# State-space stage: the scale-and-add of a finished slice moved and cut in quarters, edge operations spread over slots

## The chip, the cores and the metric

The kernel runs on one core of a Trainium2 chip. The metric is the device time of one execution in microseconds. Engines are named as in the profile: PE (matmul), PEld (its weight load), DVE (VectorE), ACT (ScalarE), POOL (GpSimd), SP (the engine that issues most DMAs).

## The reference, cut to what matters

A batch of 2 x 2048 tokens of 256 features goes through two layers: gated linear attention with a feed-forward part and routed experts, then a state-space (Mamba-2) part and a second routed-expert part. The change lies in the state-space part, which for each sequence computes

```python
xn = _rms(x, norm_w)
z, xc, B, C, dt = jnp.split(xn @ in_proj_w.T, [D_INNER, 2 * D_INNER, 2 * D_INNER + gn, 2 * D_INNER + 2 * gn], axis=-1)
...
conv_out = conv_b[None, :, None] + sum((conv_w[None, :, k, None] * xp[:, :, k:k + s] for k in range(D_CONV)))
xc = jax.nn.silu(conv_out)
...
h = dA * h + B_t[..., :, None] * x_t[..., None, :]
y_t = jnp.einsum('bhnp,bhn->bhp', h, C_t) + D_param[None, :, None] * x_t
...
y = _rms(y, inner_norm_w)
y = y * jax.nn.silu(z)
return x + (y @ out_proj_w.T) * RES_MULT
```

D_INNER is 3072 (48 heads of 64), the state has 128 rows, the convolution 4 taps. The inner norm divides by the root of the mean square of y over all 3072 channels, one factor for each token; since it is the same for every channel, the kernel multiplies it in after the output projection.

## The kernel before, in words

The stages follow one another: attention with the feed-forward part (to about 805 us), experts and the front of the second layer (to about 1860 us), and the state-space stage `ssm` to the end. The change is in `ssm` (lines 2177 to 2640); one line of the first stage changes too (L1108, which scales the output projection's weights on DVE once for each of 24 channel tiles).

`ssm` works in the layout channels x tokens. A slice is 512 tokens (TS); there are G = 8 of them, four for each sequence. A slice passes through NCT = 24 channel tiles of 128; a unit g is one tile of one slice, N = 192 units in all. Every engine runs the same loop `for k in BEATS`, one beat for each unit, with the steps of several units in it (software pipelining); a slot is the beat's place in its slice, t = k % 24. The order on each engine is written out by hand, and engines wait for each other by counting semaphores (`done(engine, name, g)` waits until step `name` of unit g is done).

For unit g, in order of the data: PE `project` X and Z (L59 to L61, into one bank each); ACT `convolve` copies the X bank's last three columns to halo (L2408) and starts the convolution cv (L2410); DVE `convolve` adds the three columns that come from the tokens before this slice (cv<-cv,edge, L2549) and three taps (L2554); ACT `gate` (tanh of Z, L2416) and `tanh` (L2432); DVE `gate` and `silu` (L2560, L2565, giving xs); PE `turn` (L2376) and ACT `tokens` (L2447) give x_tok. For the part inside a chunk of 128 tokens ACT makes decays: `differences` (Relu, L2424, 2 x 4 operations) and `decays` (Exp of 128x1024, L2441); POOL multiplies them by the scores (`decayed`, mm, L2482) and makes xd (`to_end`, L2489); PE does `scores`, `update` (bank UPD) and `from_state`; DVE `scan` (L2587), `own_tokens` (L2594, t2) and `state_part` (L2601, t1). Three units later POOL adds y = t1 + t2 (L2499), multiplies by the gate (yz, L2503) and sums the squares that ACT makes (L2437) into y2 (L2513). PE `project_out` (L2359) adds yz times the output weights over the 24 tiles into two banks OUT.

At the change of slice there is extra work:
- `mean_square` on PE (L2367) sums y2 over the channels into bank XT, the bank that `turn` uses; it stands in the beat k with k - 4 the last unit of a slice (slot 3 of the next slice).
- `inverse_norm` on ACT (L2452 Ln, L2454 Exp), in that beat between `differences(k, 1)` and `decays(k)`. Ln needs another function table than the rest, so a table load stands ahead of each of the two.
- `evacuate` on DVE (L2606) multiplies the OUT banks by that factor into proj, at the start of the next beat (slot 4), and `add` (L2612) adds proj to acc at the end of that beat, after `state_part`.
- `edges` on DVE prepares the three columns for half of the 24 tiles, five short operations in a row (L2535, 2536, 2537, 2539, 2541) between `silu` and `scan`: in slot 13 for the next slice's first half, in slot 1 for this slice's second half.
- SP's `keep` writes acc out and `sums` loads the next, both in slot 8; weights are fetched two units ahead into rings of R = 3.

Of the kernel before, what the change touches and what calls it, by code (L numbers as in the profile page):

```python
# [5 lines left out]
F32 = mybir.dt.float32  # L6
# [7 lines left out]
P = 128  # L14
# [213 lines left out]
def layer0(nc, pool, bank, xT, gla_w, gla_wo, ffn0, m_dram, ffn_dram, wi_dram, wo_dram, acc_dram, moe0, rows_dram,  # L228
# [11 lines left out]
    with ExitStack() as own:  # L240
# [112 lines left out]
        with nc.Block(no_gpsimd_drain=True) as block:  # L353
# [544 lines left out]
            def _(dve):  # L898
# [200 lines left out]
                def scale_out(n):  # L1099
                    if n is None or n < NT - 1:  # L1100
                        return
                    if n == NT - 1:
                        done(dve, "low", n - 1)
                        dve.memset(s_raw[:], 0.0).then_inc(ph["s_zero"], 1)
                        return
                    split_in(dve, n)
                    split_kept(dve, n - 1)
                    dve.tensor_scalar(s_out[:, 2 * MP_IN:2 * MP_IN + MP_OUT], s_raw[:, MP_IN:MP_VEC],  # L1108
                                      s_raw[:, MP_VEC + 6:MP_VEC + 7], 0.5, ALU.mult, ALU.mult).then_inc(ph["s_wo"], 1)
# [1067 lines left out]
def ssm(nc, pool, bank, m_dram, wi_dram, wo_dram, a_drams, ea_drams, dec_dram, acc_dram, f_dram, outT, st, col):  # L2177
# [3 lines left out]
    with ExitStack() as own:  # L2181
# [12 lines left out]
        taps = sb("taps", [P, NCT, 5])  # L2194
        halo, edge = sb("halo", [P, NCT, 3]), sb("edge", [P, NCT, 3])
        edge1, edge2 = sb("edge1", [P, NCT, 2]), sb("edge2", [P, NCT, 1])
# [9 lines left out]
        yz = sb("yz", [P, 2, TS])  # L2206
        y2, yr = sb("y2", [P, TS]), sb("yr", [P, TS])
        proj = sb("proj", [P, KD, TS])
# [27 lines left out]

        BEATS = range(N + 6)
        LAST = NCT - 1

        with nc.Block(no_gpsimd_drain=True) as block:  # L2240

            @block.sync
            def _(sp):
# [34 lines left out]
                def keep(s):  # L2278
                    done(sp, "sum", s)
                    sp.dma_start(outT[s // NS, :, :, step(s)], acc[:]).then_inc(ph["kept"], 16)  # L2280
# [12 lines left out]
                for k in range(-1, N + 1):  # L2293
                    if has(k + 2):
                        weights_in(k + 2)
                        log_decay(k + 2)
                    if has(k + 1):
                        since_start(k + 1)
                    if has(k - 1):
                        weights_out(k - 1)  # L2300
                    s, t = k // NCT, k % NCT
                    if t == 4 and s + 1 < G:
                        inputs(s + 1)
                        decays(s + 1)
                    if t == 8 and 0 < s:
                        keep(s - 1)
                    if t == 8 and has(k):
                        sums(s)
                    if k == (NS - 1) * NCT + 4:
                        start()  # L2310
# [4 lines left out]
            def _(pe):  # L2315
# [20 lines left out]
                def update(g):  # L2336
                    done(pe, "xd", g)
                    done(pe, "state", g - 1, NJ)
                    for j in range(NJ):
                        i = pe.matmul(bank[:, UPD, chunk(j)], b_tok[:, g // NCT * NJ + j, :], xd[:, j, :],  # L2340
                                      start=True, stop=True)
# [10 lines left out]
                def project_out(g):  # L2352
# [3 lines left out]
                    if t == 0:  # L2356
                        done(pe, "evac", s - 1)
                    for m in range(KD):
# [3 lines left out]

                def mean_square(s):
                    done(pe, "y2", s * NCT + LAST)
                    done(pe, "x_tok", min(s * NCT + LAST + 3, N - 1))
                    done(pe, "xs", min(s * NCT + LAST + 4, N - 1))
                    pe.matmul(bank[:, XT, :], col("mean_di"), y2[:], start=True, stop=True).then_inc(ph["yms"], 1)  # L2367

                def turn(g):
                    done(pe, "xs", g)  # L2370
                    done(pe, "x_tok", g - 1)
                    s, t = g // NCT, g % NCT
                    if t >= 3:
                        done(pe, "yr_ln", s - 1)
                    for j in range(NJ):
# [3 lines left out]
                for k in BEATS:  # L2379
                    if has(k):  # L2380
                        landed(pe, "wi", k)
                        done(pe, "tap", k - 1, NR)
                        project(k, X, 1, "xp")
                        done(pe, "zs", k - 1)
                        project(k, Z, 0, "zp")
# [5 lines left out]
                    if has(k - 2):  # L2391
                        from_state(k - 2)
                    e = k - 4
                    if has(e) and e % NCT == LAST:
                        mean_square(e // NCT)
                    if has(k - 4):
# [5 lines left out]
            def _(act):  # L2402
# [40 lines left out]
                def tokens(g):  # L2443
# [3 lines left out]
                    act.activation(x_tok[:].rearrange("p j c -> p (j c)"), bank[:, XT, :], ACT.Copy).then_inc(ph["x_tok"], 1)  # L2447

                def inverse_norm(s):
                    done(act, "yms", s)  # L2450
                    done(act, "evac", s - 1)
                    act.activation(yr[:], bank[:, XT, :], ACT.Ln, bias=col("eps5")).then_inc(ph["yr_ln"], 1)  # L2452
                    done(act, "yr_ln", s)
# [4 lines left out]
                act.wait_ge(ph["taps"], 1)  # L2458
                for k in BEATS:
                    if has(k):  # L2460
                        convolve(k)
                        gate(k)
                        differences(k, 0)
                        tanh(k)
                    if has(k - 3):
                        square(k - 3)
                    if has(k):
                        differences(k, 1)
                    e = k - 4
                    if has(e) and e % NCT == LAST:  # L2470
                        inverse_norm(e // NCT)
                    if has(k):
                        decays(k)
# [3 lines left out]
            def _(pl):  # L2477
# [27 lines left out]
                def squares(g):  # L2505
# [3 lines left out]
                    if t == 0:  # L2509
                        done(pl, "yms", s - 1)  # L2510
                        pl.tensor_copy(y2[:], ys[:]).then_inc(ph["y2"], 1)
                    else:
                        pl.tensor_tensor(y2[:], y2[:], ys[:], ALU.add).then_inc(ph["y2"], 1)  # L2513

# [9 lines left out]
            def _(dve):  # L2524
                def edges(s, half):

                    ts = slice(half * HALF, (half + 1) * HALF)
                    n = 5 * (2 * s + half)
                    src = halo[:, ts, :] if s % NS else vec[:, ts, 8:11]
                    if s % NS:  # L2530
                        done(dve, "halo", (s - 1) * NCT + half * HALF + HALF - 1)

                    def tap(k, width):
                        return taps[:, ts, k:k + 1].broadcast_to([P, HALF, width])
                    dve.tensor_tensor(edge[:, ts, :], src, tap(0, 3), ALU.mult).then_inc(ph["edge_op"], 1)  # L2535
                    dve.tensor_tensor(edge1[:, ts, :], src[:, :, 1:3], tap(1, 2), ALU.mult).then_inc(ph["edge_op"], 1)
                    dve.tensor_tensor(edge2[:, ts, :], src[:, :, 2:3], tap(2, 1), ALU.mult).then_inc(ph["edge_op"], 1)
                    dve.wait_ge(ph["edge_op"], n + 3)
                    dve.tensor_tensor(edge[:, ts, 0:2], edge[:, ts, 0:2], edge1[:, ts, :], ALU.add).then_inc(ph["edge_op"], 1)
                    dve.wait_ge(ph["edge_op"], n + 4)  # L2540
                    i = dve.tensor_tensor(edge[:, ts, 0:1], edge[:, ts, 0:1], edge2[:, ts, :], ALU.add)
                    i.then_inc(ph["edge_op"], 1)
                    dve.wait_ge(ph["edge_op"], n + 5)
                    dve.sem_inc(ph["edge"], 1)

                def convolve(g):
                    t = g % NCT
                    done(dve, "c0", g)
                    dve.tensor_tensor(cv[:, 0:3], cv[:, 0:3], edge[:, t, :], ALU.add).then_inc(ph["tap"], 1)  # L2549
                    for k in range(NR - 1):  # L2550
# [51 lines left out]

                def evacuate(s):
                    done(dve, "out", s * NCT + LAST)
                    done(dve, "yr", s)
                    dve.tensor_tensor(proj[:], bank[:, OUT:OUT + KD, :], yr[:].unsqueeze(1).broadcast_to([P, KD, TS]), ALU.mult)\  # L2606
                        .then_inc(ph["evac"], 1)

                def add(s):
                    done(dve, "evac", s)  # L2610
                    done(dve, "acc", s, 16)
                    dve.tensor_tensor(acc[:], acc[:], proj[:], ALU.add).then_inc(ph["sum"], 1)  # L2612

                dve.wait_ge(ph["taps"], 1)
                edges(0, 0)
                edges(0, 1)
                dve.wait_ge(ph["init"], 16)
                for k in BEATS:
                    e = k - 5
                    if has(e) and e % NCT == LAST:  # L2620
                        evacuate(e // NCT)
                    if has(k):
# [3 lines left out]
                    s, t = k // NCT, k % NCT  # L2626
                    if t == HALF + 1 and s + 1 < G:
                        edges(s + 1, 0)
                    if t == 1 and 0 < s < G:
                        edges(s, 1)  # L2630
                    if has(k - 1):
                        scan(k - 1)
                        own_tokens(k - 1)
                    if has(k - 2):
                        state_part(k - 2)
                    if has(e) and e % NCT == LAST:
                        add(e // NCT)
        ph.clear()
# [106 lines left out]
```

## Time and profile before

| what | value |
|---|---|
| median of 3 runs | 3530.08 us (3525.43 to 3531.92) |
| the profiled execution, its own time | 3529.03 us |
| its span, first to last instruction | 3527.2 us |
| busy: PE / DVE / ACT / POOL | 2864.8 / 2347.1 / 1967.0 / 1822.8 us |
| mean granted clock of PE | 0.884 of full speed |

The span is what the views below show; the profiled execution's own time lies 1.8 us above it and 1.05 us below the median of the runs. In a timeline each line is a start (us from the span's start), a duration (us), the engine, the source line, the operation, its output<-inputs with their shapes and how often it stands in a row; in brackets the time that the engine idled ahead of it and what ended that. A duration contains the time in which an operation that has begun waits for its data, so the same operation can appear with several lengths.

### The profile page before, as it was taken

The numbers are of one execution on the slowest core, as the hardware profiler recorded it, in microseconds if no ns is written. First come the engines' busy times: TensorE is split into PE (matmuls) and PEld (weight loads), VectorE is DVE, ScalarE is ACT, GpSimd is POOL, SyncE is SP. The second block draws the span as 40 slices with busy tenths as digits, with TensorE's granted clock in tenths as the row PEclk, the third lists the DMA queues.
The fourth block names the chain that finished last, engine by engine and source line by source line (L and its number), as shares of the span: only waits on it lengthen the run. The fifth ranks groups of instructions, "written<-read, shape, count | busy, mean of one in ns | idle before, by whom it ended". The sixth has DMA issues, their size and how long they took to land. (4 is left out here: it accounts for less than half of the span.)

```text
span 3527.2 us, 55467 instructions
## 1 busy us (share of the span) xinstructions
PE 2864.8 (81%) x16828; PEld 2106.9 (60%) x16828; DVE 2347.1 (67%) x5175; ACT 1967.0 (56%) x4355; POOL 1822.8 (52%) x1365
## 2 busy tenths in 40 slices
PE   5688898887548856618756999999999999999998
PEld 2355565665338734417735767767676776767675
DVE  3356556555345446634536888888888888888886
ACT  3233333432234434424435777777777777777776
POOL 2212112116300043412334888888888888888887
PEclk7678888997769966758868999999999999999999
DMA  3244343445643273354647656666665656556563
GB/s 132 62 136 145 125 149 115 157 141 177 186 101 102 95 252 103 110 120 149 186 151 203 175 178 190 181 188 174 194 186 168 201 168 196 173 177 191 167 186 107
DMA packets 309966, 555.59 MB, mean 158 GB/s; under 512 B 47920, under 2 KB 158768, under 8 KB 309552
## 3 DMA queue, kind: packets, MB, share of 16 engines
q1 hardware_dynamic: 295856, 514.28, 48.1%
q0 software_dynamic: 13824, 37.77, 3.4%
q8 instruction: 146, 2.39, 0.3%
q14 instruction: 140, 1.15, 0.1%
HBM read 435.25 MB, written 116.66 MB: 156 GB/s over the span
## 5 line engine op out<-in xcount | busy, mean ns | idle before, releaser
L2482 POOL TENSOR_TENSOR mm<-mt,cb 128x1024 f32<-128x1024 f32 x192 | 461.9, 2406 | 243.5 <-ACT mt L2441 243.5
L2424 ACT ACTIVATE mt<-a_wide,a_tok 128x128 f32<-128x128 f32 x1536 | 485.9, 388 | 13.8 <-POOL mm L2482 12.7
L2554 DVE SCALAR_TENSOR_TENSOR cv<-bank,taps,cv 128x509 f32<-128x509 f32 (+2 forms) x576 | 428.6, 744 | 13.7
L2359 PE MATMUL bank<-yz,wo 128*128 128x512 f32 x768 | 362.9, 595 | 0.0
L59 PE MATMUL bank<-f,wi 128*128 128x512 f32 x768 | 321.1, 418 | 12.0 <-DMA wi<-ssm_wi_split 12.0
L61 PE MATMUL bank<-f,wi 128*128 128x512 f32 x768 | 304.6, 397 | 0.0
L60 PE MATMUL bank<-f,wi 128*128 128x512 f32 x768 | 304.2, 396 | 0.0
L865 POOL TENSOR_TENSOR l_s_out<-l_s_raw,l_s_out 128x512 fp32r<-128x512 f32 (+1 forms) x33 | 47.6, 1443 | 427.5 <-DVE l_s_out L1108 338.6
L2332 PE MATMUL bank<-mm,x_tok 128*64 128x128 f32 x3072 | 211.0, 280 | 63.7 <-POOL mm L2482 43.1
L2503 POOL TENSOR_TENSOR yz<-y,zs 128x512 f32<-128x512 f32 x192 | 245.4, 1278 | 15.1
L2332 PEld LDWEIGHTS bank<-mm,x_tok 128*64 128x64 f32 x3072 | 164.9, 137 | 147.2 <-POOL mm L2482 146.5
L2499 POOL TENSOR_TENSOR y<-t 128x512 f32<-128x512 f32 x192 | 245.3, 1278 | 2.8 <-DVE t L2601 2.5
L2513 POOL TENSOR_TENSOR y<-y,ys 128x512 f32<-128x512 f32 x184 | 234.4, 1274 | 19.1 <-ACT ys L2437 19.1
L1712 POOL DMA_INDIRECT fr_ring<-expert_scratch,disp_place x64 | 67.0, 1047 | 327.2 <-POOLq L79 308.8
L2549 DVE TENSOR_TENSOR cv<-cv,edge 128x3 f32<-128x3 f32 x192 | 133.4, 695 | 145.5 <-ACT cv L2410 136.7
L2340 PE MATMUL bank<-xd,b_tok 128*128 128x128 f32 x1536 | 224.3, 290 | 5.3 <-POOL xd L2489 5.3
L2340 PEld LDWEIGHTS bank<-xd,b_tok 128*128 128x128 f32 x1536 | 187.4, 192 | 38.8 <-POOL xd L2489 35.9
L2489 POOL TENSOR_TENSOR xd<-x_tok,w_tok 128x512 f32<-128x512 f32 x192 | 209.1, 1089 | 0.0
L2441 ACT ACTIVATE mt<-mt 128x1024 f32<-128x1024 f32 x192 | 203.4, 1059 | 5.9
L2432 ACT ACTIVATE bank<-cv 128x512 f32<-128x512 f32 x192 | 115.6, 602 | 153.2 <-DVE cv L2554 153.2
L2587 DVE SCALAR_TENSOR_TENSOR part<-part,dec,bank 128x64 f32<-128x64 f32 x768 | 181.5, 278 | 13.6
L2359 PEld LDWEIGHTS bank<-yz,wo 128*128 128x128 f32 x768 | 132.7, 192 | 96.4 <-issue 96.0
(442 smaller groups left out, 7628.7 us busy)
## 6 DMA issues: line engine op xcount, KB each, us to landing
wi<-ssm_wi_split SPq DMA_DIRECT2D x192, 512.0 KB
a_wide<-a_scratch SPq DMA_DIRECT2D x192, 512.0 KB, 5.9
l_fw<-ffn_split SPq DMA_DIRECT2D x72, 768.0 KB, 5.1
ea<-ea_scratch SPq DMA_DIRECT2D x384, 128.0 KB, 3.2
wo<-ssm_wo_scaled SPq DMA_DIRECT2D x192, 128.0 KB, 3.2
ssm_wi_split<-l_s_out SPq DMA_DIRECT2D x24, 512.0 KB, 2.9
sorted_scratch<-fr_zeros SPq DMA_DIRECT2D x4, 3072.0 KB
ey_x<-sorted_scratch SPq DMA_DIRECT2D x96, 128.0 KB, 2.2
```

Of the source, the lines that this page charges most:

```text
L59: pe.matmul(out, wh, xh, start=first, stop=False)
L60: pe.matmul(out, wh, xl, start=False, stop=False)
L61: return pe.matmul(out, wl, xh, start=False, stop=last)
L2332: i = pe.matmul(bank[h * PH:(h + 1) * PH, INTRA, chunk(j)], x_tok[:, j, h * PH:(h + 1) * PH], mm[:, h, chunk(j)], start=True, stop=True)
L2340: i = pe.matmul(bank[:, UPD, chunk(j)], b_tok[:, g // NCT * NJ + j, :], xd[:, j, :], start=True, stop=True)
L2359: i = pe.matmul(bank[:, OUT + m, :], wo[:, g % R, m * P:(m + 1) * P], yz[:, g % 2], start=t == 0, stop=t == LAST)
L2424: i = act.activation(mt[:, h, chunk(j)], a_wide[:, g % R, h, chunk(j)], ACT.Relu, bias=a_tok[:, s * NJ + j, 2 * t + h:2 * t + h + 1], scal ...
L2482: pl.tensor_tensor(mm[:], mt[:], cb[:, s * NJ:(s + 1) * NJ, :].rearrange("p j t -> p (j t)") .unsqueeze(1).broadcast_to([P, 2, TS]), ALU.m ...
L2499: pl.tensor_tensor(y[:], t1[:], t2[:, g % 2], ALU.add).then_inc(ph["y"], 1)
L2503: pl.tensor_tensor(yz[:, g % 2], y[:], zs[:, g % NS], ALU.mult).then_inc(ph["yz"], 1)
L2513: pl.tensor_tensor(y2[:], y2[:], ys[:], ALU.add).then_inc(ph["y2"], 1)
L2554: dve.scalar_tensor_tensor(cv[:, a:TS], bank[:, X, 0:TS - a], taps[:, t, k:k + 1], cv[:, a:TS], ALU.mult, ALU.add).then_inc(ph["tap"], 1)
```

## The change

DVE's `evacuate` goes. ACT gets an `evacuate` that copies the two OUT banks to proj, at the start of slot 4, ahead of `convolve`; `inverse_norm` follows behind `convolve` of that beat. `mean_square` moves to the same beat, between the two projections, and writes bank UPD; y2 is double buffered. DVE multiplies proj by the factor (`scale`) and adds it to acc (`add`) in quarters of 128x256, one operation at the end of each beat of slots 6 to 13: scale in the even slots, add in the odd ones; for the last slice all eight come behind the loop. The edge operations are issued one a slot (13 to 17, 1 to 5). `keep` and `sums` move from slot 8 to slot 15. L1108 writes its output as F32 in place of FP32R.

```diff
-                    dve.tensor_scalar(s_out[:, 2 * MP_IN:2 * MP_IN + MP_OUT], s_raw[:, MP_IN:MP_VEC],
+                    dve.tensor_scalar(s_out[:, 2 * MP_IN:2 * MP_IN + MP_OUT].bitcast(F32), s_raw[:, MP_IN:MP_VEC],
                                       s_raw[:, MP_VEC + 6:MP_VEC + 7], 0.5, ALU.mult, ALU.mult).then_inc(ph["s_wo"], 1)
...
-        halo, edge = sb("halo", [P, NCT, 3]), sb("edge", [P, NCT, 3])
+        halo, first = sb("halo", [P, NCT, 3]), sb("edge", [P, NCT, 3])
...
-        y2, yr = sb("y2", [P, TS]), sb("yr", [P, TS])
+        y2, yr = sb("y2", [P, 2, TS]), sb("yr", [P, TS])
+        PIECE = TS // 2
...
-        BEATS = range(N + 6)
+        BEATS = range(N + 7)
...
                 def keep(s):
-                    done(sp, "sum", s)
+                    done(sp, "sum", s, 4)
...
-                    if t == 8 and 0 < s:
+                    if t == 15 and 0 < s:
                         keep(s - 1)
-                    if t == 8 and has(k):
+                    if t == 15 and has(k):
                         sums(s)
...
                 def update(g):
                     done(pe, "xd", g)
                     done(pe, "state", g - 1, NJ)
+                    if g % NCT >= 3:
+                        done(pe, "yr_ln", g // NCT - 1)
...
-                        done(pe, "evac", s - 1)
+                        done(pe, "raw", s - 1)
...
                 def mean_square(s):
+
+                    g = min(s * NCT + LAST + 3, N - 1)
                     done(pe, "y2", s * NCT + LAST)
-                    done(pe, "x_tok", min(s * NCT + LAST + 3, N - 1))
-                    done(pe, "xs", min(s * NCT + LAST + 4, N - 1))
-                    pe.matmul(bank[:, XT, :], col("mean_di"), y2[:], start=True, stop=True).then_inc(ph["yms"], 1)
+                    done(pe, "u", g)
+                    done(pe, "state", g, NJ)
+                    pe.matmul(bank[:, UPD, :], col("mean_di"), y2[:, s % 2], start=True, stop=True).then_inc(ph["yms"], 1)
...
-                    s, t = g // NCT, g % NCT
-                    if t >= 3:
-                        done(pe, "yr_ln", s - 1)
...
                         project(k, X, 1, "xp")
+                    e = k - 5
+                    if has(e) and e % NCT == LAST:
+                        mean_square(e // NCT)
+                    if has(k):
                         done(pe, "zs", k - 1)
                         project(k, Z, 0, "zp")
...
-                    e = k - 4
-                    if has(e) and e % NCT == LAST:
-                        mean_square(e // NCT)
...
+                def evacuate(s):
+                    act.wait_ge(ph["out"], (s + 1) * NCT)
+                    done(act, "sum", s - 1, 4)
+                    act.activation(proj[:], bank[:, OUT:OUT + KD, :], ACT.Copy).then_inc(ph["raw"], 1)
+
                 def inverse_norm(s):
                     done(act, "yms", s)
-                    done(act, "evac", s - 1)
-                    act.activation(yr[:], bank[:, XT, :], ACT.Ln, bias=col("eps5")).then_inc(ph["yr_ln"], 1)
+                    done(act, "evac", s - 1, 4)
+                    act.activation(yr[:], bank[:, UPD, :], ACT.Ln, bias=col("eps5")).then_inc(ph["yr_ln"], 1)
                     done(act, "yr_ln", s)
                     act.activation(yr[:], yr[:], ACT.Exp, scale=-0.5).then_inc(ph["yr"], 1)
...
+                    e = k - 5
+                    if has(e) and e % NCT == LAST:
+                        evacuate(e // NCT)
                     if has(k):
                         convolve(k)
+                    if has(e) and e % NCT == LAST:
+                        inverse_norm(e // NCT)
+                    if has(k):
                         gate(k)
                         differences(k, 0)
                         tanh(k)
...
-                    e = k - 4
-                    if has(e) and e % NCT == LAST:
-                        inverse_norm(e // NCT)
-                    if has(k):
...
                     if t == 0:
-                        done(pl, "yms", s - 1)
-                        pl.tensor_copy(y2[:], ys[:]).then_inc(ph["y2"], 1)
+                        done(pl, "yms", s - 2)
+                        pl.tensor_copy(y2[:, s % 2], ys[:]).then_inc(ph["y2"], 1)
                     else:
-                        pl.tensor_tensor(y2[:], y2[:], ys[:], ALU.add).then_inc(ph["y2"], 1)
+                        pl.tensor_tensor(y2[:, s % 2], y2[:, s % 2], ys[:], ALU.add).then_inc(ph["y2"], 1)
...
-                def edges(s, half):
+                def edge(s, half, i):
 
                     ts = slice(half * HALF, (half + 1) * HALF)
                     n = 5 * (2 * s + half)
                     src = halo[:, ts, :] if s % NS else vec[:, ts, 8:11]
-                    if s % NS:
-                        done(dve, "halo", (s - 1) * NCT + half * HALF + HALF - 1)
 
                     def tap(k, width):
                         return taps[:, ts, k:k + 1].broadcast_to([P, HALF, width])
-                    dve.tensor_tensor(edge[:, ts, :], src, tap(0, 3), ALU.mult).then_inc(ph["edge_op"], 1)
-                    dve.tensor_tensor(edge1[:, ts, :], src[:, :, 1:3], tap(1, 2), ALU.mult).then_inc(ph["edge_op"], 1)
-                    dve.tensor_tensor(edge2[:, ts, :], src[:, :, 2:3], tap(2, 1), ALU.mult).then_inc(ph["edge_op"], 1)
-                    dve.wait_ge(ph["edge_op"], n + 3)
-                    dve.tensor_tensor(edge[:, ts, 0:2], edge[:, ts, 0:2], edge1[:, ts, :], ALU.add).then_inc(ph["edge_op"], 1)
-                    dve.wait_ge(ph["edge_op"], n + 4)
-                    i = dve.tensor_tensor(edge[:, ts, 0:1], edge[:, ts, 0:1], edge2[:, ts, :], ALU.add)
-                    i.then_inc(ph["edge_op"], 1)
-                    dve.wait_ge(ph["edge_op"], n + 5)
-                    dve.sem_inc(ph["edge"], 1)
+                    if i == 0 and s % NS:
+                        done(dve, "halo", (s - 1) * NCT + half * HALF + HALF - 1)
+                    if i < 3:
+                        o = (first, edge1, edge2)[i]
+                        dve.tensor_tensor(o[:, ts, :], src[:, :, i:3], tap(i, 3 - i), ALU.mult).then_inc(ph["edge_op"], 1)
+                    if i == 3:
+                        dve.wait_ge(ph["edge_op"], n + 3)
+                        dve.tensor_tensor(first[:, ts, 0:2], first[:, ts, 0:2], edge1[:, ts, :], ALU.add).then_inc(ph["edge_op"], 1)
+                    if i == 4:
+                        dve.wait_ge(ph["edge_op"], n + 4)
+                        dve.tensor_tensor(first[:, ts, 0:1], first[:, ts, 0:1], edge2[:, ts, :], ALU.add).then_inc(ph["edge"], 1)
+                        dve.sem_inc(ph["edge_op"], 1)
...
-                    dve.tensor_tensor(cv[:, 0:3], cv[:, 0:3], edge[:, t, :], ALU.add).then_inc(ph["tap"], 1)
+                    dve.tensor_tensor(cv[:, 0:3], cv[:, 0:3], first[:, t, :], ALU.add).then_inc(ph["tap"], 1)
...
-                def evacuate(s):
-                    done(dve, "out", s * NCT + LAST)
-                    done(dve, "yr", s)
-                    dve.tensor_tensor(proj[:], bank[:, OUT:OUT + KD, :], yr[:].unsqueeze(1).broadcast_to([P, KD, TS]), ALU.mult)\
-                        .then_inc(ph["evac"], 1)
-
-                def add(s):
-                    done(dve, "evac", s)
-                    done(dve, "acc", s, 16)
-                    dve.tensor_tensor(acc[:], acc[:], proj[:], ALU.add).then_inc(ph["sum"], 1)
+                def scale(s, i):
+
+                    m, ts = i // 2, slice(i % 2 * PIECE, (i % 2 + 1) * PIECE)
+                    dve.wait_ge(ph["raw"], s + 1)
+                    dve.wait_ge(ph["yr"], s + 1)
+                    dve.tensor_tensor(proj[:, m, ts], proj[:, m, ts], yr[:, ts], ALU.mult).then_inc(ph["evac"], 1)
+
+                def add(s, i):
+
+                    m, ts = i // 2, slice(i % 2 * PIECE, (i % 2 + 1) * PIECE)
+                    dve.wait_ge(ph["evac"], 4 * s + i + 1)
+                    dve.wait_ge(ph["acc"], 16 * (s + 1))
+                    dve.tensor_tensor(acc[:, m, ts], acc[:, m, ts], proj[:, m, ts], ALU.add).then_inc(ph["sum"], 1)
...
-                edges(0, 0)
-                edges(0, 1)
+                for i in range(10):
+                    edge(0, i // 5, i % 5)
                 dve.wait_ge(ph["init"], 16)
                 for k in BEATS:
-                    e = k - 5
-                    if has(e) and e % NCT == LAST:
-                        evacuate(e // NCT)
                     if has(k):
                         convolve(k)
                         gate(k)
                         silu(k)
                     s, t = k // NCT, k % NCT
-                    if t == HALF + 1 and s + 1 < G:
-                        edges(s + 1, 0)
-                    if t == 1 and 0 < s < G:
-                        edges(s, 1)
+                    if 0 <= t - HALF - 1 < 5 and s + 1 < G:
+                        edge(s + 1, 0, t - HALF - 1)
+                    if 0 <= t - 1 < 5 and 0 < s < G:
+                        edge(s, 1, t - 1)
                     if has(k - 1):
                         scan(k - 1)
                         own_tokens(k - 1)
                     if has(k - 2):
                         state_part(k - 2)
-                    if has(e) and e % NCT == LAST:
-                        add(e // NCT)
+                    if s and 6 <= t < 14 and s < G:
+                        (add if t % 2 else scale)(s - 1, (t - 6) // 2)
+                for i in range(4):
+                    scale(G - 1, i)
+                for i in range(4):
+                    add(G - 1, i)
```

## Rows read from the trace of the kernel before

**Rows 1.** Busy time of the engines in one slice (granted PE clock, DMA share, GB/s last)

```profile
core 0: us, PE busy (x) PEld busy (x) DVE busy (x) ACT busy (x) POOL busy (x), PEclk, DMA share, GB/s
2284.40:2488.30 203.90, 194.27 (x1251) 143.43 (x1251) 179.74 (x397) 158.85 (x365) 172.18 (x120) 1.00 0.62 182
```

**Rows 2.** Timeline of an ordinary beat, from one product mm to the next

```profile
2218.96 2.42 POOL L2482 TENSOR_TENSOR mm<-mt,cb 128x1024 f32<-128x1024 f32 x1 [0.94 <-ACT mt L2441]
...
2219.91 0.18 ACT L2408 ACTIVATE halo<-bank 128x3 f32<-128x3 f32 x1 [0.55 <-PE bank L61]
...
2220.80 0.60 DVE L2549 TENSOR_TENSOR cv<-cv,edge 128x3 f32<-128x3 f32 x1 [0.84 <-ACT cv L2410]
...
2221.32 0.60 ACT L2416 ACTIVATE tz<-bank 128x512 f32<-128x512 f32 x1 [0.55 <-PE bank L61]
...
2221.34 1.04 POOL L2489 TENSOR_TENSOR xd<-x_tok,w_tok 128x512 f32<-128x512 f32 x1
...
2223.66 0.60 ACT L2432 ACTIVATE bank<-cv 128x512 f32<-128x512 f32 x1 [0.58 <-DVE cv L2554]
...
2226.01 1.06 ACT L2441 ACTIVATE mt<-mt 128x1024 f32<-128x1024 f32 x1
...
2227.15 2.40 POOL L2482 TENSOR_TENSOR mm<-mt,cb 128x1024 f32<-128x1024 f32 x1 [0.95 <-ACT mt L2441]
```

**Rows 3.** Timeline of the beat with the inverse norm

```profile
2097.77 2.40 POOL L2482 TENSOR_TENSOR mm<-mt,cb 128x1024 f32<-128x1024 f32 x1 [0.98 <-ACT mt L2441]
...
2104.78 1.28 ACT L2452 ACT_TABLE_LOAD   x1
...
2106.08 0.69 ACT L2452 ACTIVATE yr<-bank,tab 128x512 f32<-128x512 f32 x1
...
2108.08 0.63 ACT L2454 ACTIVATE yr<-yr 128x512 f32<-128x512 f32 x1
...
2109.74 2.36 POOL L2482 TENSOR_TENSOR mm<-mt,cb 128x1024 f32<-128x1024 f32 x1 [3.95 <-ACT mt L2441]
```

**Rows 4.** Timeline of the beat with the addition to acc

```profile
2117.86 2.41 POOL L2482 TENSOR_TENSOR mm<-mt,cb 128x1024 f32<-128x1024 f32 x1 [0.94 <-ACT mt L2441]
...
2118.78 2.57 DVE L2612 TENSOR_TENSOR acc<-acc,proj 128x1024 f32<-128x1024 f32 x1
...
2120.22 2.04 POOL L2489 TENSOR_TENSOR xd<-x_tok,w_tok 128x512 f32<-128x512 f32 x1
...
2121.28 1.00 DVE L2549 TENSOR_TENSOR cv<-cv,edge 128x3 f32<-128x3 f32 x1
...
2128.03 2.38 POOL L2482 TENSOR_TENSOR mm<-mt,cb 128x1024 f32<-128x1024 f32 x1 [0.98 <-ACT mt L2441]
```

**Rows 5.** Timeline around the five edge operations of slot 13

```profile
2191.18 0.18 DVE L2535 TENSOR_TENSOR edge<-halo,taps 128x36 f32<-128x36 f32 x1
...
2191.28 1.25 DVE L2536 TENSOR_TENSOR edge<-halo,taps 128x24 f32<-128x24 f32 x1
...
2193.43 2.42 POOL L2482 TENSOR_TENSOR mm<-mt,cb 128x1024 f32<-128x1024 f32 x1 [0.93 <-ACT mt L2441]
...
2202.62 2.39 POOL L2482 TENSOR_TENSOR mm<-mt,cb 128x1024 f32<-128x1024 f32 x1 [0.99 <-ACT mt L2441]
```

**Rows 6.** All instructions of L2601 and L2606 (min/median/max ns, first and last start)

```profile
L2601 DVE TENSOR_TENSOR t<-bank,ea x192: 680/683/691, 1900.3 to 3510.3; 128x512 f32<-128x512 f32 x192
...
L2606 DVE TENSOR_TENSOR proj<-bank,yr x8: 1223/1224/1226, 2108.8 to 3520.8; 128x1024 f32<-128x1024 f32 x8
```

**Rows 7.** All instructions of L1108

```profile
L1108 DVE TENSOR_SCALAR l_s_out<-l_s_raw x24: 344/346/1130, 230.3 to 797.3; 128x256 fp32r<-128x256 f32 x24
```

**Rows 8.** Timeline of the end of the span

```profile
3514.01 1.26 POOL L2503 TENSOR_TENSOR yz<-y,zs 128x512 f32<-128x512 f32 x1
...
3516.55 1.13 PE L2367 MATMUL bank<-y,tab 128*128 128x512 f32 x2 [2.94 <-POOL y L2513]
3517.51 3.23 PE L2359 MATMUL bank<-yz,wo 128*128 128x512 f32 x4
...
3522.04 1.22 DVE L2612 TENSOR_TENSOR acc<-acc,proj 128x1024 f32<-128x1024 f32 x1
```

## The prediction

> **What bounds the kernel now.** I read first the busy time of the engines over one slice of the state-space stage, then the timeline of an ordinary beat, then the timelines of the beats that are longer than the others, last the end of the span. In one slice of 203.9 us PE is busy 194 us, DVE 180, POOL 172 and ACT 159 [rows 1]: no engine is simply full, so the reader should look for a loop through several of them.
>
> The ordinary beat shows that loop [rows 2]. POOL starts the product mm (L2482) at 2218.96 and again at 2227.15, so a beat lasts 8.19 us. While mm runs, DVE comes to its first operation of the next unit, the three-element sum cv<-cv,edge (L2549): it has two SBUF inputs, and it takes 0.60 us and ends at 2221.40, where mm ends (2221.38). Then come the taps, ACT's tanh (L2432 at 2223.66, released by the taps), the square, the four Relu operations and the Exp (L2441, 2226.01 to 2227.07), and the Exp releases the next mm. So what puts off the sum behind mm, or ACT between the taps and the Exp, lengthens the beat one for one; what fits into DVE's time ahead of the end of mm costs nothing.
>
> Three places at a change of slice are longer. ACT loads a table (1.28 us), runs Ln, loads the other table and runs Exp, 3.93 us from 2104.78 to 2108.71, and from mm to mm that beat lasts 11.97 us, 3.79 over the ordinary 8.18; the next one (2109.74 to 2117.86) is 0.06 under it [rows 3, 4]. The beat with the addition acc<-acc,proj (L2612) lasts 2128.03 - 2117.86 = 10.17, 1.99 over [rows 4]. A beat with the five edge operations lasts 2202.62 - 2193.43 = 9.19, 1.01 over [rows 5], and there are two of these for each change (slots 1 and 13). Together 3.79 - 0.06 + 1.99 + 2 x 1.01 = 7.74 us for a change, seven times: 54 us is all that the change could win inside the loop.
>
> **How DVE and POOL take turns.** This decides the sum, and the beat with the addition shows it best [rows 4]. L2612 starts at 2118.78, 0.92 us after mm, and has to wait for the end of mm (2120.27); it ends at 2121.35. POOL's next product xd, ordinarily 1.04 us [rows 2], starts at 2120.22 and takes 2.04: it waits in its turn until the addition is through. And DVE's next operation, the three-element sum, starts at 2121.28 and takes 1.00: it waits until xd ends (2122.26). They alternate, so a second DVE operation with two SBUF inputs ahead of the sum costs its own length *and* a whole xd. Products with one input in a PSUM bank don't wait: L2601, t<-bank,ea, runs in every beat while mm does and never takes over 0.69 us, and L2606, proj<-bank,yr, takes 1.22 in all eight slices [rows 6].
>
> **The change, part by part, for one change of slice.**
>
> *Edge operations, one a slot.* The two groups of five become ten single ones, in slots 13 to 17 and 1 to 5, each between silu and scan. In the old group the first operation passed in 0.18 us and the second waited 1.25 [rows 5]. A single one therefore costs DVE 0.18 if it passes and about 1.25 if it waits. DVE ordinarily reaches the end of its beat 0.92 us after mm starts and the sum gets through at the end of mm, 2.42 after [rows 2, 4]: 1.5 us of cover. Both fit in, so I take 0; without that cover it would be the 1.01 of the group of five for each. Gain 2 x 1.01 = 2.02.
>
> *Copying out and the norm on ACT.* `evacuate` adds a copy of 128x1024 out of PSUM; the trace has no such copy on ACT, the nearest row is the Exp of 128x1024 at 1.06 us [rows 2]. It stands ahead of `convolve`, where ACT idles 0.55 for the projection; the two table loads, Ln and Exp move to behind `convolve`, where ACT idles 0.55 ahead of L2416 and 0.58 ahead of the tanh [rows 2]. So 1.06 + 3.79 of new path less 1.68 of idle time that it uses up: 3.17 in place of 3.79. Ends: 2.6 (a copy of half that time) and 4.2 (no more than 0.65 of the idle time is of use). The mean-square matmul now stands between the two projections on PE, so Z's projection is late, and `update` waits for the Ln, since the two share a bank; both are covered by ACT's delay, since L2416 can't start before the new Exp is through. The double buffer y2 frees POOL's copy from waiting for the mean-square matmul, which was hidden behind the table loads: 0. The DVE product L2606 that goes lay in that same wait: 0.
>
> *Scale and sum in quarters.* In slots 6 to 13 DVE ends each beat with one operation on 128x256: four scales, four sums. The scale now reads proj from SBUF and yr from SBUF, so it is no longer like L2606 but like L2612 and L2549: two SBUF inputs. The 36 elements of L2535 take 0.18 and the 1024 of L2606 1.22 [rows 5, 6], about 1.05 ns an element, so a quarter takes 0.81 us less than the whole. Each arrives at the same point as the old addition, 0.92 after mm starts, so it waits for mm, xd waits for it, and the next sum waits for xd: 1.99 - 0.81 = 1.18 us. Nothing gives it back, as scan, t1 and the next mm all follow from the same late taps. Ends for one: 1.00 (xd's wait alone, the row of the sum [rows 4]) and 1.41 (that and the quarter's whole 0.41). Eight of them: 9.44 (8.0 to 11.3), where 1.99 stood.
>
> Here the Trainium skill speaks against the change. SBUF — State Buffer, section "SBUF: two separate sides", says that a VectorE operation with two SBUF inputs and a GpSimd operation that reads SBUF take a shared port pair as an exclusive lock for the whole instruction, the loser blocked in full. By that rule all eight quarters pay, as in my sum; had one gone by the old row of the multiplication, L2606, the four scales would be free. The trace agrees: xd 2.04 in place of 1.04.
>
> *The rest.* `keep` and `sums` (two DMA issues on SP) move from slot 8 to slot 15, behind the last quarter's slot 13; the weights are fetched up to two units ahead, as they were at slot 8, where no beat is stretched: 0. L1108 writes F32 in place of FP32R, 24 times 0.34 us [rows 7] in a stage in front; as a loss or gain at most half of each, 4 us, and DVE doesn't bound that stage: I take 0.
>
> *The end.* Before, y2 is ready at 3516.5, the mean-square matmul runs, then the last four projections, which take 3.23 us, and the addition ends at 3523.26 [rows 8]. After, the projections come first, from yz's end at 3515.27; then copy (1.06), the 3.93 of tables, Ln and Exp in line behind it, where the first load used to run ahead, and eight quarters at some 0.3 each (256 elements at 1.05 ns). With 2.3 us for the four projections (the pace of the two matmuls of the mean square, 1.13) to 3.2 that is 3524.9 to 3525.9: 1.7 to 2.6 later; I take 2.
>
> **Sum.** One change: 3.17 - 0.06 + 9.44 = 12.55 in place of 7.74, so 4.81 more; seven of them 33.7, and the end 2: 35.7 us. The profiled execution took 3529.0 us (span 3527.2), so 3564.7; its time is 1.05 under the median of the three runs, 3530.1. I predict **3565 us**. With the low ends (8.0 + 2.6) it is +20 + 1.7, 3550; with the high ends (11.3 + 4.2) +54 + 2.6, 3586.
>
> **Rivals.**
> *The sum follows the quarter directly.* If a quarter is so short that DVE's next operation is in before xd asks, each costs only what is left of it after mm and not xd: the addition ran for 1.08 us from the end of mm, a quarter would for 0.27. 8 x 0.27 + 3.17 - 0.06 = 5.3 in place of 7.74, seven times -17, and +2 at the end: 3514, **faster**. It decides whether xd starts more or less than a quarter's length after mm. For it: the quarter has only a quarter of the addition's length. Against it: xd is dispatched at the end of mm (2221.34 [rows 2]), and even the 0.18 us of L2535 let POOL in between, since L2536 waited 1.25 [rows 5]. Chance 0.09.
> *Only the sums pay.* If the scales pass like L2606, it is 4 x 1.18 + 3.17 - 0.06 = 7.8 against 7.74: +2 in all, 3531, **no change** (within 0.2%, 7 us, about what a measurement of this kernel can tell). Against it are L2549 and L2612, which are of the same form. Chance 0.05.
> *The edge operations lose their cover too.* If a waiting one (1.25) uses up the 1.5 us, with the quarters in slot 13 or after a late beat, up to ten pay 1.01: +71, 3636; half of them 3600. For it: the cover is tight. Against it: the first operation of each group passed. Chance 0.09.
> My forecast gets 0.77.
>
> **Range and chances.** The forecast's own range is 3550 to 3586, and it holds most but not all of its 0.77. To leave out no more than 2 in 10 I take it up to 3598, which takes in the milder half of the last rival, and down to 3548; the faster case and the one of no change stay outside. Faster 0.09; same 0.05; slower 0.77 + 0.09 = 0.86.
>
> **What would show it.** Right: beats of some 9.4 us from slot 6 to 13 of every slice but the first, in each a quarter that ends 0.3 after mm, an xd of about 1.3 and a three-element sum of about 1.0; one beat of about 11.3 where the tables are loaded; no long beat in the other slots, the edge operations at 0.2 to 1.3. Wrong: a three-element sum that ends right behind the quarter, with xd after it; scales that take 0.4 while mm runs; beats over 9 us in slots 14 to 17 or 1 to 3; or a table beat of over 12 us.

## The result and the profile after

The changed kernel takes 3561.22 us (median of 10 runs, 3553.42 to 3568.86) where the kernel before took 3528.92 beside it: a ratio of 1.0092, 95% interval 1.0076 to 1.0108, so it is slower by 32.3 us. The profiled execution has a span of 3556.8 us. The ratios here and below leave out two executions that took far longer than the others of their kernel (7120.2 us of the kernel before, 6153.8 of the variant with the quarters behind scan).

The stages ahead of the state-space stage are the same but for some us from execution to execution: the first product mm starts between 1871 and 1885 us in all the profiled executions told of here. So the stage is read from its first mm to its last, which frees the numbers of that. It is 3499.26 - 1883.21 = 1616.05 us before and 3526.85 - 1879.38 = 1647.47 after: +31.4. Behind the last mm, to the end of the last addition, 24.00 became 25.94: +1.94.

The busy times of a slice, which answer to [rows 1]; the columns are the same:

```profile
2284.49:2492.89 208.40, 194.89 (x1251) 142.75 (x1251) 188.18 (x403) 159.70 (x366) 172.87 (x121) 1.00 0.58 178
```

The slice is 4.5 us longer, and DVE is busy for 8.4 us more although it has little more to compute: an operation that waits for its turn counts as busy. In what follows PSUM is the memory of the banks that the matmuls write, and SBUF holds all other tiles. The timeline of the beats with the quarters of slots 6 and 7, against [rows 2, 4]:

```profile
2127.95 2.42 POOL L2492 TENSOR_TENSOR mm<-mt,cb 128x1024 f32<-128x1024 f32 x1 [0.94 <-ACT mt L2444]
...
2128.88 1.77 DVE L2618 TENSOR_TENSOR proj<-proj,yr 128x256 f32<-128x256 f32 x1
...
2130.30 1.25 POOL L2499 TENSOR_TENSOR xd<-x_tok,w_tok 128x512 f32<-128x512 f32 x1
...
2130.57 1.00 DVE L2559 TENSOR_TENSOR cv<-cv,edge 128x3 f32<-128x3 f32 x1
...
2137.33 2.38 POOL L2492 TENSOR_TENSOR mm<-mt,cb 128x1024 f32<-128x1024 f32 x1 [0.98 <-ACT mt L2444]
...
2138.24 1.75 DVE L2625 TENSOR_TENSOR acc<-acc,proj 128x256 f32<-128x256 f32 x1
...
2139.68 1.22 POOL L2499 TENSOR_TENSOR xd<-x_tok,w_tok 128x512 f32<-128x512 f32 x1
...
2139.92 1.00 DVE L2559 TENSOR_TENSOR cv<-cv,edge 128x3 f32<-128x3 f32 x1
```

The scale starts 0.93 us after mm, waits for its end (2130.37) and ends at 2130.65; xd is 0.2 longer than its 1.04; the three-element sum waits for xd's end (2131.55). This beat lasts 2137.33 - 2127.95 = 9.38 us, and the eight of a slice 9.33 to 9.38, in all seven slices. The beat with the tables, against [rows 3]:

```profile
2100.62 2.40 POOL L2492 TENSOR_TENSOR mm<-mt,cb 128x1024 f32<-128x1024 f32 x1 [1.60 <-ACT mt L2444]
...
2100.92 1.02 ACT L2455 ACTIVATE proj<-bank 128x1024 f32<-128x1024 f32 x1
...
2102.69 1.28 ACT L2460 ACT_TABLE_LOAD   x1
...
2106.52 0.58 ACT L2419 ACTIVATE tz<-bank 128x512 f32<-128x512 f32 x1
...
2111.64 2.39 POOL L2492 TENSOR_TENSOR mm<-mt,cb 128x1024 f32<-128x1024 f32 x1 [0.93 <-ACT mt L2444]
```

It lasts 11.02 (10.96 in the last slice) where it lasted 11.97. All other beats behind the first two of the stage are ordinary ones, those with an edge operation too.

### The profile page after: what moved, and what is told of

It reads as the page before. It is cut to its first block and busy times, and to the rows that moved or that the text cites. A ratio compares the mean times of both kernels' runs of the same rounds, so it can differ in the third digit from the quotient of the medians.

```text
span 3556.8 us, 55578 instructions
## 1 busy us (share of the span) xinstructions
PE 2851.3 (80%) x16828; PEld 2093.7 (59%) x16828; DVE 2408.2 (68%) x5223; ACT 1973.6 (55%) x4363; POOL 1824.1 (51%) x1365
## 5 line engine op out<-in xcount | busy, mean ns | idle before, releaser
L2559 DVE TENSOR_TENSOR cv<-cv,edge 128x3 f32<-128x3 f32 x192 | 143.9, 750 | 114.8 <-ACT cv L2413 105.0
```

## The experiments

Each starts from the changed kernel, and the edits are cut to what matters. A beat is the time from mm to mm. Where no ratio stands there was one execution, and it is read by its trace.

**Whole operations in two slots** (ratio to before 0.9989, interval 0.9972 to 1.0005).

```diff
-                    if s and 6 <= t < 14 and s < G:
+                    if s and 6 <= t < 8 and s < G:
...
-                    dve.tensor_tensor(acc[:, m, ts], acc[:, m, ts], proj[:, m, ts], ALU.add).then_inc(ph["sum"], 1)
+                    dve.tensor_tensor(acc[:], acc[:], proj[:], ALU.add).then_inc(ph["sum"], 1)
```

> The scale and the addition are one operation of 128x1024 each, in slots 6 and 7, at the same place at the end of DVE's beat; nothing else changes. Theory (each DVE operation with two SBUF inputs behind t1 costs its length after the end of mm and one xd): two beats of 10.17 us, as the beat with the addition had before, and none of 9.35, so 3.98 in place of 9.36 us a slice, seven times -5.4: a span of about 3519 us. Rival (the cost goes by the elements that are multiplied and added, which are as many): slices of 208.4 us as in the changed kernel, a span of about 3557.

```profile
2144.04 2.38 POOL L2492 TENSOR_TENSOR mm<-mt,cb 128x1024 f32<-128x1024 f32 x1 [0.98 <-ACT mt L2444]
...
2144.95 2.55 DVE L2621 TENSOR_TENSOR acc<-acc,proj 128x1024 f32<-128x1024 f32 x1
...
2146.38 2.03 POOL L2499 TENSOR_TENSOR xd<-x_tok,w_tok 128x512 f32<-128x512 f32 x1
...
2147.43 1.00 DVE L2559 TENSOR_TENSOR cv<-cv,edge 128x3 f32<-128x3 f32 x1
```

Two beats of 10.17 and 10.14 in place of the eight. First to last mm 1613.2 us, 34.3 less than in the changed kernel: the cost goes by turns, not by elements. One beat of the fourth slice took 11.35 (PE waited for weights, see the last section). Two slices had one more beat of 9.2 in slot 8: there ACT idled 0.79 and 0.80 us for the projection, so the three-element sum came only when mm ended (2156.60 and 2767.97), and waited a whole xd. Together that is why it isn't the full 38. The span is 3527.7, with a first mm 5.8 us later than in the changed kernel.

**Eighths in 16 slots.**

```diff
-        PIECE = TS // 2
+        PIECE = TS // 4
...
-                    if s and 6 <= t < 14 and s < G:
+                    if s and 6 <= t < 22 and s < G:
```

> The quarters are cut in two once more: 16 operations of 128x128 in slots 6 to 21, keep and sums in slot 23. Theory (a turn costs the operation's own rest, some 0.13 us, and a whole xd, some 0.9 to 1.0): beats of 9.2 us in 16 slots, 16.4 in place of 9.36 us a slice, seven times +7: a span of about 3606. Rival 1 (by elements): no change, 3557. Rival 2 (an operation this short lets DVE's three-element sum in ahead of xd): beats of 8.3, a span of about 3505.

The 16 beats take 9.19 to 9.27, but for one of 12.06 in the fourth slice (weights again); a slice takes 215.6, the span 3607.2 us.

```profile
2125.23 2.41 POOL L2492 TENSOR_TENSOR mm<-mt,cb 128x1024 f32<-128x1024 f32 x1 [0.94 <-ACT mt L2444]
...
2126.15 1.64 DVE L2618 TENSOR_TENSOR proj<-proj,yr 128x128 f32<-128x128 f32 x1
2127.61 1.09 POOL L2499 TENSOR_TENSOR xd<-x_tok,w_tok 128x512 f32<-128x512 f32 x1
2127.71 1.00 DVE L2559 TENSOR_TENSOR cv<-cv,edge 128x3 f32<-128x3 f32 x1
```

Half the work, and the sum still waits a whole xd. So the faster rival of the prediction falls: even an operation with 0.15 us left after mm doesn't let the sum in ahead of xd.

**Quarters between scan and own_tokens** (ratio to before 0.9902, interval 0.9869 to 0.9935).

```diff
                     if has(k - 1):
                         scan(k - 1)
+                    if s and 6 <= t < 14 and s < G:
+                        (add if t % 2 else scale)(s - 1, (t - 6) // 2)
+                    if has(k - 1):
                         own_tokens(k - 1)
                     if has(k - 2):
                         state_part(k - 2)
-                    if s and 6 <= t < 14 and s < G:
-                        (add if t % 2 else scale)(s - 1, (t - 6) // 2)
```

> The same eight quarters in the same slots, but issued between scan and own_tokens, when POOL has ended the sum of squares and waits for the Exp. Theory (what costs is the turn with POOL, not DVE's time, of which 1.5 us ahead of the end of mm are free): beats of 8.2 to 8.3 us in slots 6 to 13, quarters of 0.42 us, slices of about 199.5 in place of 208.4: a span of about 3494. Rival (DVE's own program is too long, and what is added to it lengthens the beat by its length): beats of 8.6, a span of about 3514.

```profile
2119.21 0.42 DVE L2618 TENSOR_TENSOR proj<-proj,yr 128x256 f32<-128x256 f32 x1
2119.54 0.74 DVE L2604 SCALAR_TENSOR_TENSOR t<-xs,vec,bank 128x512 f32<-128x512 f32 x1
2119.55 2.41 POOL L2492 TENSOR_TENSOR mm<-mt,cb 128x1024 f32<-128x1024 f32 x1 [0.95 <-ACT mt L2444]
2120.20 0.69 DVE L2611 TENSOR_TENSOR t<-bank,ea 128x512 f32<-128x512 f32 x1
2121.39 0.60 DVE L2559 TENSOR_TENSOR cv<-cv,edge 128x3 f32<-128x3 f32 x1 [0.50 <-ACT cv L2413]
```

All quarters in the loop take 0.42 to 0.43, mm is not held up, and DVE still waits 0.50 for ACT ahead of the sum, where it waited 0.84 in [rows 2], and then for mm. The beats are 8.16 to 8.27, the slices 199.2: the same instructions at another place of the beat cost nothing, and DVE's length is not the bound. One beat, in the fourth slice, takes 12.63 (weights; see the last run).

**A scale with one input in PSUM.** The output isn't scaled by the norm.

```diff
+                    if s and 6 <= t < 14 and s < G and t % 2 == 0:
+                        done(dve, "inter", k - 2)
+                        scale(s - 1, (t - 6) // 2, bank[:, INTER, 0:PIECE])
                     if has(k - 2):
                         state_part(k - 2)
-                    if s and 6 <= t < 14 and s < G:
-                        (add if t % 2 else scale)(s - 1, (t - 6) // 2)
+                    if s and 6 <= t < 14 and s < G and t % 2:
+                        add(s - 1, (t - 6) // 2)
```

> The four scales of a slice read the bank INTER as second input in place of the factor in SBUF, and stand ahead of t1, which has the same bank as input and runs while mm does; the additions stay as they are. The output is therefore not scaled by the norm. Theory (an operation with one input in PSUM doesn't take turns with POOL): scales of 0.42 us in every slice, beats of 8.18 us after the even slots and 9.35 after the odd ones, four times 1.17 less a slice: a span of about 3524. Rival (any DVE operation added while mm runs costs 1.17): no change, 3557.

```profile
2120.17 2.41 POOL L2492 TENSOR_TENSOR mm<-mt,cb 128x1024 f32<-128x1024 f32 x1 [0.94 <-ACT mt L2444]
2120.48 0.42 DVE L2618 TENSOR_TENSOR proj<-proj,bank 128x256 f32<-128x256 f32 x1
...
2120.81 0.69 DVE L2611 TENSOR_TENSOR t<-bank,ea 128x512 f32<-128x512 f32 x1
...
2122.51 2.30 DVE L2564 SCALAR_TENSOR_TENSOR cv<-bank,taps,cv 128x509 f32<-128x509 f32 x3
...
2128.34 2.41 POOL L2492 TENSOR_TENSOR mm<-mt,cb 128x1024 f32<-128x1024 f32 x1 [0.95 <-ACT mt L2444]
...
2129.26 1.78 DVE L2625 TENSOR_TENSOR acc<-acc,proj 128x256 f32<-128x256 f32 x1
```

The scale runs through while mm does, and its beat is about 8.17; the addition's is 9.37. Slices of 203.8 (the fourth 206.0, with one beat of 10.39 for weights), a span of 3518.8. The scale also stands at another place here, ahead of t1, but that is not what frees it: t1 (L2611), which also has one input in PSUM, now starts 0.64 us after mm and still takes 0.69, whereas the changed kernel's scales in the loop start 0.70 to 0.93 after mm and take 1.74 to 1.99. So it is the second input in SBUF that makes an operation take turns, and the copy-out by ACT is what put it there for the scales.

**The edge operations in a row again.**

```diff
+                    if t == 1 and 0 < s < G:
+                        for i in range(5):
+                            edge(s, 1, i)
...
```

> The five edge operations are issued in a row again, in slots 1 and 13, in the changed kernel. Theory (a group makes DVE 2.1 us late, over the 1.5 us that are free ahead of the end of mm): slot 1 gives a beat of 9.19 us as before; in slot 13 the last addition then comes after the end of mm, waits for xd, and the three-element sum waits for POOL's y behind it, so a beat of about 10.8 in place of 9.35: +2.4 a slice, a span of about 3574. Rival (each group costs its 1.01 whatever stands behind it): +2.0, about 3571, with 10.36 in slot 13. Rival (spreading them gained nothing): 3557.

Slot 1 gives 9.19, slot 13 gives 10.57 to 10.59, between the two values that were expected; the timeline shows the theory's mechanism:

```profile
2192.23 1.04 POOL L2499 TENSOR_TENSOR xd<-x_tok,w_tok 128x512 f32<-128x512 f32 x1
2192.75 0.80 DVE L2625 TENSOR_TENSOR acc<-acc,proj 128x256 f32<-128x256 f32 x1
2193.24 1.44 POOL L2509 TENSOR_TENSOR y<-t 128x512 f32<-128x512 f32 x1
2193.48 1.23 DVE L2559 TENSOR_TENSOR cv<-cv,edge 128x3 f32<-128x3 f32 x1
```

The addition comes late, waits for xd, y waits for it, and the sum waits for y. Slices of 210.7 (the fourth 211.9, with one beat of 10.59 in slot 6 for weights), a span of 3567.9: spreading the edge operations is worth 2.3 us a slice here.

**The copy cut to four columns.** In all slices but the first, proj keeps old values in all but these columns.

```diff
-                    act.activation(proj[:], bank[:, OUT:OUT + KD, :], ACT.Copy).then_inc(ph["raw"], 1)
+                    o, b = (proj[:, 0, 0:4], bank[:, OUT, 0:4]) if s else (proj[:], bank[:, OUT:OUT + KD, :])
+                    act.activation(o, b, ACT.Copy).then_inc(ph["raw"], 1)
```

> ACT's copy of the output banks is cut to 128x4 in all slices but the first, so the output of the later slices is wrong; tables, Ln and Exp stay. Theory (the copy takes 0.91 us of ACT's time, of which 0.55 were idle): the beat with the tables falls from 11.02 to about 10.65 us. Rival 1 (the whole copy is on the path): 10.0. Rival 2 (it is hidden): 11.02. In the span it is 2.5, 7 or 0 us of 3557.

The beat with the tables is 10.77 in place of 11.02: 0.25 less, where 0.37, 1.0 or nothing was expected. ACT's timeline:

```profile
2305.23 0.58 ACT L2450 ACTIVATE x_tok<-bank 128x512 f32<-128x512 f32 x1
2305.70 0.17 ACT L2456 ACTIVATE proj<-bank 128x4 f32<-128x4 f32 x1
2306.36 0.17 ACT L2411 ACTIVATE halo<-bank 128x3 f32<-128x3 f32 x1 [0.49 <-PE bank L61]
```

From x_tok's start to halo's it is 1.13 us here, as in an ordinary beat, and 1.38 with the whole copy.

**Edge operations two a slot.**

```diff
+                    if 0 <= t - 1 < 3 and 0 < s < G:
+                        for i in range(2 * (t - 1), min(5, 2 * t)):
+                            edge(s, 1, i)
...
```

> The edge operations are issued two a slot, in slots 1 to 3 and 13 to 15. The second of two has to wait for POOL's sum of squares, about 1.25 us. Theory (up to 1.5 us of delay on DVE are covered by the wait for the end of mm): beats of 8.2 us after slots 1, 2 and 14 and 9.35 still after slot 13, slices of 208.4, a span of about 3557. Rival (a wait of an edge operation costs what the group of five cost, 1.01 us): four more of these a slice, 212.5, about 3585.

```profile
2088.23 0.17 DVE L2547 TENSOR_TENSOR edge<-halo,taps 128x12 f32<-128x12 f32 x1
2088.26 1.27 POOL L2523 TENSOR_TENSOR y<-y,ys 128x512 f32<-128x512 f32 x1
2088.43 1.15 DVE L2550 TENSOR_TENSOR edge<-edge 128x24 f32<-128x24 f32 x1
```

The second waits 1.15, and the beats of slots 1 and 2 are 8.17 to 8.21; a slice is 208.5 and the span 3556.2, against 3556.8. The cover of 1.5 us holds, but no more than that is free. One beat in all (9.16, slot 14 of the third slice) paid the 1.0: there the first of the two operations lost and waited 1.30, the second ran behind it, and t1 started 1.78 us after mm in place of the 0.31 of an ordinary beat. It ended 0.06 after mm, xd had started, and the sum waited for it (1.03).

**The best place, and the start state loaded in six parts** (ratio to before 0.9906, interval 0.9890 to 0.9923).

```diff
+                    ts = slice(4 * i, 4 * i + 4)
+                    sp.dma_start(chain[:, 0, ts], m_dram[ts, :, MP_ST:MP_W].rearrange("t p c -> p t c")).then_inc(ph["init"], 16)
...
-                    if k == (NS - 1) * NCT + 4:
-                        start()
+                    i = k - (NS - 1) * NCT - 6
+                    if 0 <= i < 12 and i % 2 == 0:
+                        start(i // 2)
```

> As the run with the quarters between scan and own_tokens, and the load of the second sequence's start state is cut in six (four tiles each, every other beat from slot 6), since there it held up the weights behind it on SP once and made one beat 12.6 us. Theory: that beat falls to about 8.2, all else as there: 4 us less, a span of about 3484, a ratio of about 0.989. Rival (the beat waits for the weights for another reason): no change.

The load also begins in slot 6 in place of slot 4. The beat of 12.63 is 8.19, and first to last mm takes 1582.7 us against 1586.7. The span, 3488.1 against 3488.0, doesn't show it, as the first mm came 4.2 us later. Both versions beat the kernel before by about 1% and the changed kernel by about 65 us (by the two ratios to the kernel before).

## Why the prediction came out as it did

- *Alternation.* Forecast 1.18 us for a quarter (9.36 a beat), measured 1.17; the wholes, the eighths and the PSUM input show that it goes by turns and by where the inputs lie. By the Trainium skill, SBUF — State Buffer, "SBUF: two separate sides", a VectorE operation with two SBUF inputs and a GpSimd operation that reads SBUF shut each other out for the whole instruction. The runs agree: a scale takes 0.42 us with a bank as input and 1.77 without, both begun while mm runs.
- *The rivals.* The sum doesn't follow the quarter directly, not even an eighth. It isn't the case that only the additions pay: the 28 scales in the loop take 1.74 to 1.99, not 0.42. The edge operations kept their cover.
- *Edge operations.* Forecast 0, measured 0. Five of the 70 in the loop waited (1.31 to 1.32), in slots 13 and 14, and their beats are as long as the others'.
- *The beat with the tables.* Here a term missed: 3.17 forecast, 2.84 measured. The tables, Ln and Exp came out as forecast (3.79 less 0.55 and 0.58, 2.66; measured 11.02 less 8.18 less 0.25, 2.59). The copy did not: 1.06 less 0.55, 0.51 forecast, 0.25 measured. Its row is 1.02, but ACT starts an operation some 0.1 us before the one ahead ends, so it takes 0.91 of ACT's time (2100.92 to halo's start at 2101.83), and the idle time in front of halo is 0.66 by the starts, not the 0.55 of the row.
- *The end.* Forecast 2, measured 1.94, in part by luck, as two terms that missed make up for each other: the last projections took 2.0 us where 2.3 to 3.2 were taken, the eight quarters 2.8 where 2.4 were.
- *Terms put at nothing.* L1108's 24 operations take a median of 0.347 us, where it was 0.346 [rows 7]; the beats around slot 15, where `keep` and `sums` now stand, are ordinary ones.
- *The sum.* +4.81 a slice forecast, +4.47 measured (208.4 against 203.9), of which the copy is 0.26 and the tables 0.07; two more misses of 0.1, in the eight turns and in the 7.74 taken for the kernel before (7.64 by the slices), cancel. The stage from first to last mm (31.4) and the end give 33.4 of the 35.7; the medians moved by 32.3.

So where did the change's gain go? Tables and edge operations gave back 0.95 + 2.02 us a slice, and the addition's beat 1.99. The eight turns took 9.4. The copy made a second operation wait, the scale, and cutting the two into eight pieces multiplied the part of a wait that doesn't shrink, xd's turn.

## What to carry to other kernels

Before cutting an operation into pieces to hide it, look at whether its cost is its length or a turn: a turn is paid once for each piece. Time to spare ahead of a turn covered a delay here in full or not at all: a three-element sum that came when mm ended, or just after, waited a whole xd. A vector operation with both inputs in SBUF belongs where GpSimd is idle, here between scan and own_tokens, where the same instructions that cost 9.4 us a slice cost nothing. And a copy out of PSUM that frees a bank can turn its reader from one that runs beside GpSimd into one that waits for it.

## What the runs showed of the hardware

When POOL's sum of squares and a DVE edge operation start within 0.02 us of each other, either can win. In the changed kernel POOL's recorded start is 0.01 to 0.02 us ahead in 19 cases; the edge operation still passes in 14 of them (0.17 to 0.19, and the sum of squares is 0.06 longer) and waits in 5:

```profile
2191.12 1.28 POOL L2523 TENSOR_TENSOR y<-y,ys 128x512 f32<-128x512 f32 x1 [0.93 <-ACT ys L2440]
2191.14 1.32 DVE L2547 TENSOR_TENSOR edge<-halo,taps 128x36 f32<-128x36 f32 x1
...
2200.47 1.34 POOL L2523 TENSOR_TENSOR y<-y,ys 128x512 f32<-128x512 f32 x1 [0.93 <-ACT ys L2440]
2200.49 0.17 DVE L2547 TENSOR_TENSOR edge<-halo,taps 128x24 f32<-128x24 f32 x1
```

By the Trainium skill, SBUF — State Buffer, "SBUF: two separate sides", the one that starts first gets the port pair; the recorded starts are not fine enough to say which that is.

And SP can hold up weights by one large issue in front of them. In the run with the quarters after scan:

```profile
2505.72 1.17 SPq L2286 DMA_DIRECT2D chain<-mamba_dram  x1
2506.94 6.34 SPq L2247 DMA_DIRECT2D wi<-ssm_wi_split  x1
...
2520.76 0.51 PE L59 MATMUL bank<-f,wi 128*128 128x512 f32 x1 [3.34 <-DMA wi<-ssm_wi_split]
```

Behind the start state's load the issue of the next weights took 6.34 us in place of 0.43, and PE waited 3.34 for weights two units later: the beat of 12.63. With the load in six parts the issue behind each takes 0.50 or 0.51, and there is no such beat. In the kernel before the same issue took 6.80 us and in the changed one 5.97; PE waited 1.21 for weights in the changed one, and no beat was longer in either. It doesn't take the quarters behind scan: with waits of 1.81 to 2.77 in the runs with whole operations, eighths, the PSUM input and the grouped edge operations, the beat of slot 6 in the fourth slice took 10.39 to 12.06.
